# Mixing-matrix loads moved to the head of a step, and kernel sums moved from GpSimd to VectorE, in the projection stage of a fused convolution, LoRA and attention kernel

## The chip, the cores and the metric

The kernel runs on one core of a Trainium2 chip. The metric is the device time of one execution in microseconds (us); lower is better. Engines are named TensorE (PE in the rows; PEld is its weight load), VectorE (DVE), ScalarE (ACT), GpSimd (POOL) and SyncE (SP). SyncE, ScalarE and GpSimd issue DMAs.

## What is computed

Input `x` has 32 samples of 128 channels by 2048 positions, in float32. Four parts follow each other; the change lies in the second and third.

```python
x = x + L0_ffn(L0_cond(x, cond), ...)     # grouped 9-tap convolution, then
                                          # conv @ kernel(2048x2048) + bias + LoRA terms
z = L1_cond(x, cond)                      # z[b] = agg_w[b](128x128) @ x[b] + agg_b[b]
out = x + L1_ffn(z, ...)                  # router, top 8 of 512 slots, gate
# with
agg_w = einsum('bk,koi->boi', att, weight)   # the "mixing matrix" of a sample
```

## The kernel before

Three stages run one after the other: `front` (convolution and all that is prepared from the small inputs), `project` (the 2048x2048 product, the LoRA terms, and z) and `attend`. The change touches `project` alone.

**The product.** A float32 product is made of three float32r products: each operand is split into a high part (ScalarE copies it, lines 935 and 941) and a remainder (VectorE subtracts, lines 1010 and 1016), and TensorE adds high*high, high*low and low*high. Two samples at a time are multiplied with a Strassen-like scheme of seven products (`PHASES = 7`) in place of eight, so sums of kernel blocks (T1 to T4) are needed as operands.

**Groups and steps.** Four sample pairs and one half of the 2048 columns make a group; there are 8 groups (numbered 0 to 7), groups 0 to 3 for the first half of the columns and 4 to 7 for the second. A group has 7 phases of 4 steps, 28 steps; in all 224. A step (`product`, line 1139) is 24 products of 128x512 on TensorE with one pair's operand; four steps share one kernel tile, so a new one begins at steps 0, 4, 8 and so on of a group. TensorE takes the tile in quarters and waits for each quarter's remainder (`k_lo`). The remainders of the first three quarters are made in the steps before; that of the fourth quarter at the head of the tile's own first step (`kernel_low(f, 3)`). VectorE also adds each step's result to y (`add`, line 1049).

**The z part.** When a sample's y is ready (at the steps listed in `FIN`, three apart, which run over into the next group), its mixing matrix `ag` is split with it (`y_high`, ScalarE line 956; `y_low`, VectorE lines 1057 and 1058), TensorE makes z two steps on (line 1125), and one step later ScalarE copies z out (line 969) and VectorE takes statistics and adds z to y (`z_use`, lines 1064 to 1067). GpSimd then stores y+z to memory (`store`, line 881, tensor `scr_yz`). `ag` has two buffers.

**The kernel sums.** Those of the first half of the columns are made in `front`. Those of the second half are made during groups 0 to 3 by GpSimd in 32 pieces of 128x128 (tile `tq`): four loads (`sums_load`, line 889), four operations (`sums`, lines 894 to 899), four stores (line 902). One set of buffers serves all pieces, so the loads of a piece wait until the stores of the piece before have landed (`t_st`).

**What sets the order.** Every engine runs its own list in program order, and the loops over `s` write this list. GpSimd's loop (line 910) puts behind each other, in a step: loads of the adapter's rows at steps 0 and 5 of a group (lines 847 to 860), the piece's loads, the store of yz, the load of the matrix of the sample that is ready two steps on, and the piece's operations and stores. Whatever waits in this list holds all that stands behind it.

Of the kernel before, what the change touches and what calls it, by code (L numbers as in the profile page):

```python
# [34 lines left out]
ALU = mybir.AluOpType  # L35
# [618 lines left out]
def project(nc, ps, a, scr, y_at, k_hi_t, k_lo_t, k_raw, a_hi_t, a_lo_t, a_raw, st_all, z0, z_at, wts, wraw):  # L654
# [8 lines left out]
    NFIN = 8 * NGRP  # L663
    with ExitStack() as ctx:
# [30 lines left out]
        tq = over("tq", [P, 8, P], F32, z_at)  # L695
# [48 lines left out]
        def use_at(slot):  # L744
# [4 lines left out]
            for m in fin_at(slot - 3):  # L749
                if m < NFIN - 8:  # L750
                    yield m

        def sample_of(m):

            g, k = divmod(m, 8)
            return g, k % 4, k < 4, 2 * (GP * (g % (NGRP // 2)) + k % 4) + (k < 4), g // (NGRP // 2)
# [82 lines left out]
        def _(pool):  # L839
# [48 lines left out]
                    for h in range(2):  # L888
                        pool.dma_start(tq[:, 2 * kh + h, :], kernel_block(a, 1, kh, h)[:, c // 4, d]).then_inc(t_in, 16)

            def sums(c):
                d = slice(c % 4 * P, (c % 4 + 1) * P)
                pool.wait_ge(t_in, 64 * (c + 1))
                pool.tensor_tensor(tq[:, 4, :], tq[:, 3, :], tq[:, 1, :], ALU.subtract).then_inc(t_ok, 1)
                pool.wait_ge(t_ok, 4 * c + 1)
                pool.tensor_tensor(tq[:, 1, :], tq[:, 1, :], tq[:, 0, :], ALU.subtract).then_inc(t_ok, 1)
                pool.tensor_tensor(tq[:, 5, :], tq[:, 4, :], tq[:, 0, :], ALU.add).then_inc(t_ok, 1)
                pool.wait_ge(t_ok, 4 * c + 3)
                pool.tensor_tensor(tq[:, 6, :], tq[:, 2, :], tq[:, 5, :], ALU.subtract).then_inc(t_ok, 1)
                pool.wait_ge(t_ok, 4 * c + 4)  # L900
                for o, t in ((T2, 5), (T3, 4), (T4, 6), (T1, 1)):
                    pool.dma_start(scr["kt"][1, o].rearrange("p (k d) -> p k d", k=KH)[:, c // 4, d],
                                   tq[:, t, :]).then_inc(t_st, 16)
# [5 lines left out]
            load_ag(1)  # L909
            for s in range(NSTEP + 4):  # L910
                g, rel = min(s // STEPS_G, NGRP - 1), s % STEPS_G
                if s < NSTEP:
                    if rel == 0:
                        load_ax(g, 0)
                        load_b(g)
                    if rel == 5:
                        load_ax(g, 1)
                if rel == 12 and g == NGRP // 2 - 1:
                    pool.wait_ge(biased, 8 * (g + 1))
                    load_bias(1)  # L920
                if s >= 8 and s % 3 == 2 and (s - 8) // 3 < 32:
                    sums_load((s - 8) // 3)
                for m in use_at(s):
                    store(m)
                for m in fin_at(s + 2):
                    if m >= 2:
                        load_ag(m)
                if s >= 10 and s % 3 == 1 and (s - 10) // 3 < 32:
                    sums((s - 10) // 3)

        @block.scalar
        def _(act):
# [74 lines left out]
        def _(dve):  # L1007
# [30 lines left out]
            def add(s):  # L1038
# [11 lines left out]
                if ph == 5:  # L1050
                    dve.wait_ge(added, added_by(g, 5, i) - 1)
                    dve.tensor_tensor(y, spare[i % 2][:, :], y, ALU.add).then_inc(added, 1)

            def y_low(m):
                g, i, b, n, cp = sample_of(m)
                dve.wait_ge(y_hi, m + 1)
                dve.tensor_tensor(agl[:, :], ag[m % 2][:, :], agh[:, :].bitcast(F32), ALU.subtract)
                dve.tensor_tensor(yl[:, :], y_of(g, i, b), yh[:, :].bitcast(F32), ALU.subtract).then_inc(y_lo, 1)
# [18 lines left out]
            for s in range(NSTEP + 4):  # L1077
                g, rel = min(s // STEPS_G, NGRP - 1), s % STEPS_G
                f, i = s // GP, s % GP
                if s < NSTEP and i == 0 and f:  # L1080
                    kernel_low(f, 3)
                if 0 < s <= NSTEP:
                    add(s - 1)
                if s < NSTEP:
                    if s + 2 < NSTEP:
                        low(s + 2)
                    if s < 3:
                        for j in ((0, 1), (2,), (3,))[s]:
                            x_bias(0, j, 0)
                    if i and f + 1 < NSTEP // GP:  # L1090
                        kernel_low(f + 1, i - 1)
                    if rel in (3, 8):
                        ax_add(g, rel // 8)
                    if rel in (4, 9):
                        ax_low(g, rel // 9)
                    if rel in (5, 6):
                        b_low(g, rel - 5)
                    for j in range(GP):
                        if rel == ((2, 5, 8, 11) if g else (8, 9, 10, 11))[j]:
                            x_bias(g, j, 1)  # L1100
                        if rel == (14, 17, 20, 23)[j] and g + 1 < NGRP:
                            x_bias(g + 1, j, 0)
                for m in fin_at(s):
                    y_low(m)
                for m in use_at(s):
                    z_use(m)
                if s == NSTEP:
                    weights_low(0)
                    weights_low(1)
                if s == NSTEP + 1:  # L1110
                    weights_low(2)
                    weights_low(3)
# [640 lines left out]
```

## Time and profile before

| what | value |
|---|---|
| time, median of 3 runs (lowest to highest) | 2651.13 us (2650.28 to 2651.15) |
| the profiled execution's own time | 2651.41 us |
| its span from the first to the last instruction | 2649.7 us |
| TensorE busy | 2493.8 us, 94% |
| VectorE busy | 1861.9 us, 70% |
| ScalarE busy | 1063.9 us, 40% |
| GpSimd busy | 548.2 us, 21% |
| mean granted clock of TensorE, share of full speed | 0.962 |

The projection stage goes from 490.7 us to about 1983 us of the span. Idle time of an engine counts only where TensorE waits in its turn. A group's start is the start of its first product (line 1160) in the timeline of TensorE.

### The profile page before, as it was taken

How to read it: one execution, taken by the hardware profiler on the slowest of the kernel's cores; microseconds unless marked ns; L12 is line 12 of the kernel's file. 1: busy time of each engine (PE TensorE's matmuls, PEld its weight loads, DVE VectorE, ACT ScalarE, POOL GpSimd, SP SyncE). 2: the span in 40 equal slices, each digit the busy share in tenths (PEclk: the TensorE clock that was granted, in tenths of full speed). 3: DMA queues.
4: the chain of work that ended last, by engine and by line, in shares of the span. 5: the costliest groups of instructions: out<-in, count | busy, mean ns of one | idle time of the engine just before them, and what ended most of it. 6: DMA issues, size and time to landing. Idle time of an engine off the chain costs nothing. (4 is left out here: it accounts for less than half of the span.)

```text
span 2649.7 us, 36654 instructions
## 1 busy us (share of the span) xinstructions
PE 2493.8 (94%) x13455; PEld 2160.4 (82%) x13455; DVE 1861.9 (70%) x2763; ACT 1063.9 (40%) x1477; POOL 548.2 (21%) x880
## 2 busy tenths in 40 slices
PE   6899999899999999679999999999969999999998
PEld 5779999788788787568788887888858999999997
DVE  4466998766776775566867767768675767767766
ACT  2233444333444443334444444444443444444443
POOL 0010443242554544442101102011011000000000
PEclk8789999899999999789999999999988999999999
DMA  5787999776877877567867768668564444444343
GB/s 196 223 289 250 379 384 389 264 254 221 295 272 255 295 260 247 187 212 236 280 252 252 264 230 289 233 231 290 204 227 160 150 163 164 149 164 163 147 166 119
DMA packets 194248, 623.11 MB, mean 235 GB/s; under 512 B 27176, under 2 KB 37904, under 8 KB 180272
## 3 DMA queue, kind: packets, MB, share of 16 engines
q1 hardware_dynamic: 139248, 412.35, 44.9%
q0 software_dynamic: 41056, 142.03, 15.9%
q10 hardware_dynamic: 13824, 67.12, 6.2%
q8 instruction: 76, 1.25, 0.2%
q14 instruction: 44, 0.36, 0.0%
HBM read 434.33 MB, written 186.55 MB: 234 GB/s over the span
## 5 line engine op out<-in xcount | busy, mean ns | idle before, releaser
L1160 PE MATMUL bank<-kh,proj_ah 128*128 128x512 f32 x1072 | 429.9, 401 | 33.1 <-DVE kl L1016 17.9
L1160 PE MATMUL bank<-kl,proj_ah 128*128 128x512 f32 x1072 | 428.0, 399 | 0.0
L1160 PE MATMUL bank<-kh,proj_al 128*128 128x512 f32 x1072 | 427.3, 399 | 0.0
L1322 PE MATMUL bank<-wts,att_zh 128*128 128x288 f32 x2048 | 364.8, 300 | 0.6 <-DVE att_zl L1507 0.6
L1160 PE MATMUL bank<-kh,ah 128*128 128x512 f32 x720 | 286.0, 397 | 25.1 <-DVE kl L1016 10.6
L1322 PEld LDWEIGHTS bank<-wts,att_zh 128*128 128x128 f32 x2048 | 301.2, 190 | 3.7 <-DVE att_zl L1507 1.0
L1160 PE MATMUL bank<-kh,al 128*128 128x512 f32 x720 | 285.5, 397 | 0.0
L1160 PE MATMUL bank<-kl,ah 128*128 128x512 f32 x720 | 285.2, 396 | 0.0
L1160 PEld LDWEIGHTS bank<-kh,proj_ah 128*128 128x128 f32 x1072 | 204.2, 190 | 87.0 <-DVE kl L1016 21.7
L1016 DVE TENSOR_TENSOR kl<-kr,kh 128x1024 fp32r<-128x1024 f32 x220 | 272.7, 1246 | 0.5
L1160 PEld LDWEIGHTS bank<-kh,proj_al 128*128 128x128 f32 x1072 | 204.0, 190 | 50.1
L1160 PEld LDWEIGHTS bank<-kl,proj_ah 128*128 128x128 f32 x1072 | 204.3, 191 | 49.2
L941 ACT ACTIVATE kh<-kr 128x1024 fp32r<-128x1024 f32 x220 | 224.7, 1045 | 34.9 <-DMA kr<-in_kernel 23.4
L1010 DVE TENSOR_TENSOR proj_al<-proj_ar,proj_ah 128x1024 fp32r<-128x1024 f32 x134 | 164.6, 1228 | 92.5 <-ACT proj_ah L935 92.5
L1322 PE MATMUL bank<-wts,att_zl 128*128 128x288 f32 x1024 | 220.8, 297 | 0.0
L969 ACT ACTIVATE proj_zo<-bank,proj_zb 128x512 f32<-128x512 f32 x128 | 80.7, 682 | 334.0 <-PE bank L1125 334.0
L935 ACT ACTIVATE proj_ah<-proj_ar 128x1024 fp32r<-128x1024 f32 x134 | 140.2, 1050 | 160.8 <-DMA proj_ar<-scr_ca 158.7
L1049 DVE TENSOR_TENSOR proj_ya<-bank,proj_ya 128x512 f32<-128x512 f32 x128 | 88.3, 690 | 152.0 <-PE bank L1160 150.7
L335 PE MATMUL bank<-fr_Th,fr_xh 128*128 128x384 f32 (+1 forms) x512 | 175.0, 342 | 18.0 <-DVE fr_xl L530 18.0
L1160 PEld LDWEIGHTS bank<-kh,ah 128*128 128x128 f32 x720 | 137.3, 191 | 59.1 <-issue 14.9
L1419 ACT ACTIVATE att_zh<-bank 128x512 fp32r<-128x512 f32 x128 | 76.1, 594 | 270.8 <-PE bank L1309 270.6
L1322 PEld LDWEIGHTS bank<-wts,att_zl 128*128 128x128 f32 x1024 | 165.8, 190 | 0.0
(248 smaller groups left out, 4960.8 us busy)
## 6 DMA issues: line engine op xcount, KB each, us to landing
proj_ar<-scr_ca SPq DMA_DIRECT2D x134, 512.0 KB, 4.9
kr<-scr_kt SPq DMA_DIRECT2D x124, 512.0 KB, 6.4
kr<-in_kernel SPq DMA_DIRECT2D x92, 512.0 KB, 5.3
ar<-scr_ca SPq DMA_DIRECT2D x88, 512.0 KB, 5.1
fr_xb<-in_xph SPq DMA_DIRECT2D x32, 1024.0 KB, 8.8
scr_ca<-fr_sums SPq DMA_DIRECT2D x16, 2048.0 KB, 13.1
scr_z<-proj_zo ACTq DMA_DIRECT2D x64, 512.0 KB, 4.6
att_yz<-scr_yz POOLq DMA_DIRECT2D x32, 1024.0 KB, 5.1
```

Source lines behind the costliest of these rows:

```text
L335: pe.matmul(out[:, o], lhs[:, g, c], rhs[:, g, d, :].rearrange("p d o -> p (d o)"), start=(s == 1 and lhs is xh and rhs is Th), stop=False ...
L935: act.activation(a_hi_t[s % NSLOT][:, :, :], a_raw[s % NSLOT][:, :, :], ACT.Copy).then_inc(a_hi, 1)
L941: act.activation(k_hi_t[f % 2][:, k, :], k_raw[f % 2][:, k, :], ACT.Copy).then_inc(k_hi, 1)
L969: copy = act.activation(zo[m % 2][:, h * BANK:(h + 1) * BANK], z_ps[h][:, :], ACT.Identity, bias=zb[:, n:n + 1])
L1010: dve.tensor_tensor(a_lo_t[s % NSLOT][:, :, :], a_raw[s % NSLOT][:, :, :], a_hi_t[s % NSLOT][:, :, :].bitcast(F32), ALU.subtract).then_inc ...
L1016: dve.tensor_tensor(k_lo_t[f % 2][:, k, :], k_raw[f % 2][:, k, :], k_hi_t[f % 2][:, k, :].bitcast(F32), ALU.subtract).then_inc(k_lo, 1)
L1049: dve.tensor_tensor(y, (spare[i % 2] if ph == 4 else chain[i])[:, :], y, ALU.add).then_inc(added, 1)
L1160: mm = pe.matmul(out[:, :], lhs[s % NSLOT][:, kc, :], rhs[f % 2][:, kc, :], start=(ph in (0, 4, 5) and kc == 0 and lhs is a_hi_t and rhs i ...
L1322: mm = pe.matmul(u_ps[h][:, 0:HW], lhs[:, k, :], wts[:, k, w, h * HW:(h + 1) * HW], start=(k == 0 and lhs is zh and w == 0), stop=(k == KC ...
L1419: act.activation(zh[:, T4 * j:T4 * (j + 1), :], t_ps[j % 2][:, :].rearrange("p (k c) -> p k c", c=P), ACT.Copy).then_inc(z_hi, 1)
```

## The change

- `load_ag` is called at the head of a step, ahead of everything else in GpSimd's list, and for the sample that is ready four steps on (two in the last group), by the new `matrix_at`. Before it was called behind the store, for two steps on.
- The four operations of a piece move from GpSimd to VectorE, to the end of a step, behind `z_use`. GpSimd keeps the loads and the stores, which now wait for VectorE.
- The pieces' loads are at steps 9, 12, 15 and so on of the program, the operations and stores at steps 11, 14, 17 and so on; before, loads at 8, 11, 14 and operations with stores at 10, 13, 16.

```diff
+        def matrix_at(slot):
+            for m in fin_at(slot + 2):
+                if m >= NFIN - 8:
+                    yield m
+            for m in fin_at(slot + 4):
+                if 2 <= m < NFIN - 8:
+                    yield m
...
-            def sums(c):
+            def sums_store(c):
                 d = slice(c % 4 * P, (c % 4 + 1) * P)
-                pool.wait_ge(t_in, 64 * (c + 1))
-                pool.tensor_tensor(tq[:, 4, :], tq[:, 3, :], tq[:, 1, :], ALU.subtract).then_inc(t_ok, 1)
-                pool.wait_ge(t_ok, 4 * c + 1)
-                pool.tensor_tensor(tq[:, 1, :], tq[:, 1, :], tq[:, 0, :], ALU.subtract).then_inc(t_ok, 1)
-                pool.tensor_tensor(tq[:, 5, :], tq[:, 4, :], tq[:, 0, :], ALU.add).then_inc(t_ok, 1)
-                pool.wait_ge(t_ok, 4 * c + 3)
-                pool.tensor_tensor(tq[:, 6, :], tq[:, 2, :], tq[:, 5, :], ALU.subtract).then_inc(t_ok, 1)
                 pool.wait_ge(t_ok, 4 * c + 4)
                 for o, t in ((T2, 5), (T3, 4), (T4, 6), (T1, 1)):
                     pool.dma_start(scr["kt"][1, o].rearrange("p (k d) -> p k d", k=KH)[:, c // 4, d],
                                    tq[:, t, :]).then_inc(t_st, 16)
...
             for s in range(NSTEP + 4):
                 g, rel = min(s // STEPS_G, NGRP - 1), s % STEPS_G
+                for m in matrix_at(s):
+                    load_ag(m)
...
-                if s >= 8 and s % 3 == 2 and (s - 8) // 3 < 32:
-                    sums_load((s - 8) // 3)
+                if s >= 9 and s % 3 == 0 and (s - 9) // 3 < 32:
+                    sums_load((s - 9) // 3)
                 for m in use_at(s):
                     store(m)
-                for m in fin_at(s + 2):
-                    if m >= 2:
-                        load_ag(m)
-                if s >= 10 and s % 3 == 1 and (s - 10) // 3 < 32:
-                    sums((s - 10) // 3)
+                if s >= 11 and s % 3 == 2 and (s - 11) // 3 < 32:
+                    sums_store((s - 11) // 3)
...
+            def sums(c):
+                dve.wait_ge(t_in, 64 * (c + 1))
+                dve.tensor_tensor(tq[:, 4, :], tq[:, 3, :], tq[:, 1, :], ALU.subtract).then_inc(t_ok, 1)
+                dve.wait_ge(t_ok, 4 * c + 1)
+                dve.tensor_tensor(tq[:, 1, :], tq[:, 1, :], tq[:, 0, :], ALU.subtract).then_inc(t_ok, 1)
+                dve.tensor_tensor(tq[:, 5, :], tq[:, 4, :], tq[:, 0, :], ALU.add).then_inc(t_ok, 1)
+                dve.wait_ge(t_ok, 4 * c + 3)
+                dve.tensor_tensor(tq[:, 6, :], tq[:, 2, :], tq[:, 5, :], ALU.subtract).then_inc(t_ok, 1)
...
                 for m in use_at(s):
                     z_use(m)
+                if s >= 11 and s % 3 == 2 and (s - 11) // 3 < 32:
+                    sums((s - 11) // 3)
```

How the lists change is shown at two places. The first is GpSimd's list in group 3, from one store of yz to the next, in the kernel before. `scr_yz` is the store, `proj_tq` the piece, `scr_kt` the place of the kernel sums in memory, `proj_ag` the matrix.

```order
L881 DMA scr_yz<-proj_yb 128x1024 [waits proj_yz_st,proj_yz_out]
L894 TENSOR_TENSOR proj_tq<-proj_tq 128x128 [waits proj_t_in]
L896 TENSOR_TENSOR proj_tq<-proj_tq 128x128 [waits proj_t_ok]
L897 TENSOR_TENSOR proj_tq<-proj_tq 128x128
L899 TENSOR_TENSOR proj_tq<-proj_tq 128x128 [waits proj_t_ok]
L902 DMA scr_kt<-proj_tq 128x128 [waits proj_t_ok]
L902 DMA scr_kt<-proj_tq 128x128 x3
L889 DMA proj_tq<-in_kernel 128x128 [waits proj_t_st]
L889 DMA proj_tq<-in_kernel 128x128 x3
L873 DMA proj_ag<-scr_agg 128x128 [waits proj_ag_in,proj_y_lo]
L881 DMA scr_yz<-proj_ya_4924 128x1024 [waits proj_yz_st,proj_yz_out]
```

The same stretch of GpSimd's list in the changed kernel:

```order
L890 DMA scr_yz<-proj_yb 128x1024 [waits proj_yz_st,proj_yz_out]
L904 DMA scr_kt<-proj_tq 128x128 [waits proj_t_ok]
L904 DMA scr_kt<-proj_tq 128x128 x3
L882 DMA proj_ag<-scr_agg 128x128 [waits proj_ag_in,proj_y_lo]
L898 DMA proj_tq<-in_kernel 128x128 [waits proj_t_st]
L898 DMA proj_tq<-in_kernel 128x128 x3
L890 DMA scr_yz<-proj_ya_4924 128x1024 [waits proj_yz_st,proj_yz_out]
```

The four operations are gone, and the matrix stands ahead of the wait for the stores' landing (`proj_t_st`) and not behind it.

The second place is VectorE's list in group 1, from the z part of step 7 to the fourth kernel remainder of step 8. Before:

```order
L1058 TENSOR_TENSOR proj_yl<-proj_ya_4924,proj_yh 128x1024
L1064 BN_STATS proj_st<-proj_zo 128x6 [waits proj_z_out]
L1064 BN_STATS proj_st<-proj_zo 128x6
L1065 TENSOR_TENSOR proj_yb<-proj_yb,proj_zo 128x1024
L1067 TENSOR_SCALAR st_all<-proj_st 128x12 [waits proj_stats]
L1016 TENSOR_TENSOR kl_50<-kr_52,kh_54 128x1024 [waits proj_k_hi,proj_kept]
L1049 TENSOR_TENSOR proj_ya<-bank,proj_ya 128x512 [waits proj_biased,proj_quarter]
```

In the changed kernel:

```order
L1067 TENSOR_TENSOR proj_yl<-proj_ya_4924,proj_yh 128x1024
L1073 BN_STATS proj_st<-proj_zo 128x6 [waits proj_z_out]
L1073 BN_STATS proj_st<-proj_zo 128x6
L1074 TENSOR_TENSOR proj_yb<-proj_yb,proj_zo 128x1024
L1076 TENSOR_SCALAR st_all<-proj_st 128x12 [waits proj_stats]
L1057 TENSOR_TENSOR proj_tq<-proj_tq 128x128 [waits proj_t_in,proj_kept]
L1059 TENSOR_TENSOR proj_tq<-proj_tq 128x128 [waits proj_t_ok]
L1060 TENSOR_TENSOR proj_tq<-proj_tq 128x128
L1062 TENSOR_TENSOR proj_tq<-proj_tq 128x128 [waits proj_t_ok]
L1017 TENSOR_TENSOR kl_50<-kr_52,kh_54 128x1024 [waits proj_k_hi]
L1050 TENSOR_TENSOR proj_ya<-bank,proj_ya 128x512 [waits proj_biased,proj_quarter]
```

The piece, with its wait for the loads (`proj_t_in`), stands right ahead of the remainder (`kl`).

## Rows read from the trace of the kernel before

**Rows 1.** Windows, groups 0 to 6: stretch, us, busy (count) by engine, clock, DMA.
```profile
490.70:657.82 167.12, 167.12 (x710) 135.34 (x711) 109.83 (x113) 63.75 (x67) 60.94 (x106) 0.98 0.75 252
657.82:840.51 182.69, 178.14 (x753) 143.44 (x752) 133.29 (x150) 77.70 (x92) 92.92 (x151) 0.97 0.80 272
840.51:1021.07 180.56, 177.24 (x754) 143.08 (x752) 133.44 (x151) 77.61 (x92) 90.95 (x148) 0.98 0.80 275
1021.07:1247.62 226.55, 187.59 (x753) 148.38 (x752) 134.24 (x151) 76.97 (x92) 87.21 (x132) 0.90 0.64 216
1247.62:1424.27 176.65, 174.46 (x754) 141.13 (x753) 129.90 (x150) 77.67 (x92) 21.26 (x40) 1.00 0.74 253
1424.27:1598.83 174.56, 174.16 (x754) 141.10 (x752) 129.81 (x150) 77.73 (x92) 21.27 (x40) 1.00 0.75 256
1598.83:1776.80 177.97, 175.89 (x754) 142.26 (x752) 129.80 (x150) 77.72 (x92) 21.28 (x40) 0.99 0.73 250
```

**Rows 2.** Waits, 1000 to 1215 us: total us, times, longest.
```profile
ACT proj_agh L956 <- DMA proj_ag<-scr_agg: 77.2, 7, 15.7
```

**Rows 3.** Timelines of GpSimd, ScalarE and TensorE, one round in group 3.
```profile
1129.79 0.54 POOL L881 DMA_DIRECT2D scr_yz<-proj_ya  x1 [12.71 <-DVE proj_ya L1065]
...
1136.24 2.17 POOL L902 DMA_DIRECT2D scr_kt<-proj_tq  x4 [0.29 <-POOL proj_tq L899]
1143.47 2.12 POOL L889 DMA_DIRECT2D proj_tq<-in_kernel  x4 [5.05 <-DMA scr_kt<-proj_tq]
1145.58 0.53 POOL L873 DMA_DIRECT2D proj_ag<-scr_agg  x1
1148.77 0.31 ACT L956 ACTIVATE proj_agh<-proj_ag 128x128 fp32r<-128x128 f32 x1 [15.18 <-DMA proj_ag<-scr_agg]
1152.38 0.77 PE L1160 MATMUL bank<-kh,proj_ah 128*128 128x512 f32 x1 [2.89 <-DVE proj_al L1010]
1157.32 0.54 POOL L881 DMA_DIRECT2D scr_yz<-proj_ya  x1 [10.68 <-DVE proj_ya L1065]
```

**Rows 4.** The same timelines, steps 5 to 8 of group 4.
```profile
1282.32 0.57 POOL L860 DMA_DIRECT2D proj_axr<-scr_ax  x1
...
1286.68 0.56 POOL L873 DMA_DIRECT2D proj_ag<-scr_agg  x1
1293.13 0.31 ACT L956 ACTIVATE proj_agh<-proj_ag 128x128 fp32r<-128x128 f32 x1 [3.64 <-DMA proj_ag<-scr_agg]
1302.79 0.50 PE L1160 MATMUL bank<-kh,ah 128*128 128x512 f32 x1 [2.19 <-DVE kl L1016]
```

**Rows 5.** Waits of GpSimd, 520 to 1210 us.
```profile
POOL proj_tq L889 <- DMA scr_kt<-proj_tq: 134.0, 30, 7.1
POOL scr_kt L902 <- POOL proj_tq L899: 9.2, 31, 0.3
```

**Rows 6.** The tile tq: durations in ns (least, median, most), and landings of its DMAs.
```profile
L894 POOL TENSOR_TENSOR proj_tq<-proj_tq x32: 453/804/1409, 535.7 to 1199.1; 128x128 f32<-128x128 f32 x32
DMA to landing us min/median/max: 1.8/4.0/8.0
```

**Rows 7.** Windows, steps 7 and 8 of group 5.
```profile
1467.15:1472.75 5.60, 5.60 (x25) 4.50 (x24) 3.35 (x5) 4.90 (x6) 0.00 (x0) 1.00 0.81 264
1472.75:1479.01 6.26, 5.86 (x25) 4.43 (x24) 6.23 (x8) 0.15 (x1) 1.09 (x2) 1.00 0.97 346
```

**Rows 8.** Groups by line, VectorE, 1255 to 1900 us: busy us, mean ns, idle before.
```profile
L1057 DVE TENSOR_TENSOR proj_agl<-proj_ag,proj_agh 128x128 fp32r<-128x128 f32 x30 | 8.6, 287 | 0.1
```

**Rows 9.** Timelines of VectorE and TensorE, steps 7 and 8 of group 5.
```profile
1467.35 0.69 DVE L1049 TENSOR_TENSOR proj_ya<-bank,proj_ya 128x512 f32<-128x512 f32 x1 [1.37 <-PE bank L1160]
1470.09 1.23 DVE L1010 TENSOR_TENSOR proj_al<-proj_ar,proj_ah 128x1024 fp32r<-128x1024 f32 x1 [2.05 <-ACT proj_ah L935]
...
1476.23 1.23 DVE L1016 TENSOR_TENSOR kl<-kr,kh 128x1024 fp32r<-128x1024 f32 x1
1477.51 0.50 PE L1160 MATMUL bank<-kh,proj_ah 128*128 128x512 f32 x1 [0.40 <-DVE kl L1016]
```

**Rows 10.** DMA issues on the page: KB each, median us from issue to landing.
```profile
scr_yz<-proj_yb POOLq DMA_DIRECT2D x32, 512.0 KB, 5.7
```

## The prediction

> **What bounds the kernel now.** I read the projection stage group by group, since the change touches nothing else. A group is 28 steps; each step begins with the first of its 24 products on TensorE. The view of windows cut at the groups' first products [rows 1] shows the same product count (753 or 754) in groups 1 to 6, so their lengths should be alike. They are not: group 5 takes 174.56 us and keeps TensorE busy for 174.16 of it, while group 3 takes 226.55 with 187.59 busy, at a granted clock of 0.90. So TensorE is the bound where nothing is late, and the difference to group 5 is waiting.
>
> Next I asked what the engines of group 3 wait for. ScalarE stands 77.2 us in 7 waits on the load of the mixing matrix (ag) [rows 2]. The timelines of one such round [rows 3] show why. GpSimd stores a sample at 1129.79, then makes a piece of kernel sums for 5.6 us, issues its four stores at 1136.24, waits 5.05 us for them to land, issues four loads at 1143.47, and only then, at 1145.58, the matrix. ScalarE, which has stood for 15.18 us, copies the matrix at 1148.77; its next operand split and VectorE's are late with it, and TensorE gets its product at 1152.38. The next sample's store is at 1157.32: a round of 27.5 us. Without that delay three steps take 174.56 * 3/28 = 18.7 us. The round closes on itself: the store waits for z, z waits for the matrix, and the matrix stands behind the sums that follow the store before.
>
> A smaller form of this stands in every later group [rows 4]: eight loads of the adapter's rows (axr, axt), from 1282.32 on 0.55 us apart, are issued ahead of the matrix at 1286.68; ScalarE waits 3.64 us, and TensorE 2.19 us at step 8's kernel remainder (kl).
>
> **The sum.** Terms 1 and 2 are what the waits cost; the rest is what the change may give back.
>
> 1. *Matrix no longer late behind sums.* In the new order of GpSimd's queue the matrix stands ahead of the piece's loads and is asked for two steps earlier. In the bad stretch it then follows only four stores of 0.54 us. From there to its use are some four steps, 4/28 of 174.56 = 24.9 us; issue and landing, with four stores (2.17 us, [rows 3]) and the longest landing of a transfer of the same 64 KB (8.0 us, [rows 6]), take under 11. I count the whole excess over group 5: group 1 8.13, group 2 6.00, group 3 51.99, group 4 2.09, group 6 3.41 us [rows 1], 71.6 in all.
> 2. *Step 8 of every group (steps count from 0).* In group 5 it takes 6.26 us, step 7, with the same products, 5.60 [rows 7]. The matrix of that step is now asked for before the eight loads, so these 0.66 us go too, in seven groups: 4.6 us. Together 76.2.
> 3. *VectorE's new work.* A piece is four subtractions or additions of 128x128; the same size and kind takes 287 ns (agl, [rows 8]), so 1.15 us, and two waits for its own results. GpSimd's wait for its own result is 0.3 us (9.2 over 31, [rows 5]). Bounds 1.15 and 1.75 us; I take 1.3, as most of GpSimd's wait there is its own start. 32 pieces are 42 us on an engine busy for 133 of 183 us in group 1; it lies beside TensorE except where VectorE is late for TensorE. That place is step 8's kernel remainder. In group 5 [rows 9] it ends at 1477.46 and TensorE waited 0.40 us, so it was due at 1477.06. VectorE had lost 2.05 us to the late matrix one step before; without it the remainder ends at 1475.41, with 1.65 us to spare. In group 1 a piece stands right ahead of that remainder (order rows above): 0.35 left, or a loss of 0.1 at the upper bound. In groups 2 and 3 the piece stands one and two steps further ahead, and VectorE's own idle 1.37 us at step 7 [rows 9] takes it. I take 0.5 us lost.
> 4. *The loop of a piece.* GpSimd's queue now has a wait for VectorE (t_ok) and VectorE one for the loads (t_in). Behind GpSimd's stand the next matrix and the yz store; behind VectorE's stands everything that feeds TensorE. The loop runs: stores issued 0.3 + 2.17, landing 134.0/31 = 4.3 on average and 7.1 at the longest, loads issued 2.12, landed 4.0 at the median and 8.0 at the longest [rows 3, 5, 6]: 12.9 us, at the longest 19.7. It has three steps, 18.7 us (17.9 in group 0, 167.12 * 3/28). Typical pieces fit with 5 us of room. Two rounds do not have that room: at the heads of groups 2 and 3 the sixteen loads of adapter rows (16 * 0.55 = 8.8 us by the spacing in [rows 4]) fall into the loop, and 4.3 of them lie beside the landing: 17.4 us typically. I take 2.4 us lost in all; the bounds are 0 and, with every piece at the longest, 31 * (19.7 - 18.7) = 31.
> 5. *Edits with nothing on the path.* GpSimd's four operations a piece go, about 5.6 us [rows 3] of its queue, which nobody waits for any more. The front stage, the attention stage and the bytes moved are unchanged. In the last group the matrix now goes ahead of the store of the same step; ScalarE needs it, and the store has no early user: nothing.
>
> 76.2 - 0.5 - 2.4 = 73.3. The profiled execution took 2651.41 us (span 2649.7 and 1.7 around it), 0.28 above the median of the runs, 2651.13: 2651.4 - 73.3 = **2578**.
>
> **A rule weighed.** The loop hangs on GpSimd issuing DMAs while VectorE works more. The rows show an issue of 0.54 us (four in 2.17) in stretches where VectorE is busy for 73% of the time [rows 1, 3]. The Trainium skill, "SBUF — State Buffer", section "SBUF: two separate sides", holds that a VectorE operation which takes both ports keeps GpSimd from writing descriptors until it ends. By that rule the loop would stretch and the third rival below would come true; the issue times of this trace show no such stretch so far.
>
> **The rivals.**
>
> *Part of it given back in the loop.* In groups 0 and 1 the 512 KB store of yz is issued just ahead of the stores of eight pieces, on the same queue. If these must wait for a whole landing of it, 5.7 us [rows 10], the loop is 18.6 us there, and 25.4 at the longest: 0.7 to 7.5 over the three steps of group 0, 4.1 in the middle. TensorE's room at its tightest step is 1.65 us (term 3), so each of the eight costs some 2.5 us: 20 us, 2598. Against it: the kernel before had the same transfers on that queue, and its stores of pieces landed 7.1 us after their issue at the latest [rows 5].
>
> *The matrix is still late.* It stands behind four stores that wait for VectorE. If that took the place of the old wait in group 3, only groups 1, 2, 4 to 7 would gain, 24 us: 2627. Against it speaks the 24.9 us of term 1.
>
> *Slower: GpSimd's issues held by VectorE.* The place is the eight issues of a piece's loop. If each waits out one VectorE operation of 1.23 us [rows 9], the loop is 12.9 + 8 * 1.23 = 22.7 us, 4.0 over three steps, and 31 loops take 124 us: 2578 + 124 = 2702. It decides from the loop at which the gain is used up, 18.7 + 73.3/31 = 21.1 us. For it: GpSimd's own compute did slow down beside VectorE (a piece's first operation took 0.45 to 1.41 us, [rows 6]). Against it: the issues did not.
>
> **How the numbers follow.** Forecast (2573 to 2586) 0.62, given back in part (2586 to 2606) 0.24, matrix still late (2606 to 2645) 0.06, loop long enough to eat the gain (about 2651) 0.02, slower 0.06. The low end is term 4 and 3 at nothing, 2575, less 2 for what group 5 itself may still lose; the high end takes in the first rival up to 2605. Outside are 0.06 of the matrix, 0.08 of the loop and a remainder, under 2 in 10. The likeliest case's own range is 2573 to 2586. A measurement of this kernel can tell about 0.2%, 5.3 us, from no change: faster 0.92, same 0.02, slower 0.06.
>
> **What would show each step.** Right: groups 1 to 6 all within 2 us of 174; ScalarE's waits for ag gone but for the last group's first; granted clock 0.99 or 1.00 in group 3; the four tq operations on VectorE near 1.3 us a piece; GpSimd's issues still 0.54. Wrong: VectorE idle before its first tq operation on a load (loop too long), a longer step 8 in group 1 than 6.3 us (term 3), or ScalarE still waiting for ag in group 3 (term 1).

## The result, and the profile after

The changed kernel takes 2588.03 us (median of four runs, 2584.83 to 2591.04) against 2651.14 of the kernel before on the same chip: a ratio of 0.9758, 95% interval 0.9741 to 0.9775. The forecast was 2578. The profiled execution took 2591.04 us, with a span of 2589.4.

The view of windows of the changed kernel, cut at the first products of groups 0 to 6 (columns as in [rows 1]):

```profile
492.74:659.84 167.10, 167.03 (x710) 134.97 (x711) 113.63 (x137) 63.97 (x67) 41.35 (x78) 0.98 0.75 249
659.84:838.37 178.53, 175.89 (x754) 142.26 (x753) 139.25 (x187) 77.62 (x92) 62.17 (x117) 0.99 0.82 279
838.37:1016.83 178.46, 176.18 (x753) 142.21 (x752) 139.34 (x190) 77.61 (x92) 59.16 (x112) 0.99 0.82 278
1016.83:1194.36 177.53, 174.20 (x753) 141.04 (x752) 137.10 (x179) 77.48 (x92) 54.01 (x102) 1.00 0.80 277
1194.36:1368.52 174.16, 174.16 (x754) 141.18 (x752) 129.90 (x150) 77.74 (x92) 21.25 (x40) 1.00 0.75 257
1368.52:1542.41 173.89, 173.89 (x753) 141.18 (x752) 129.91 (x150) 77.85 (x92) 21.27 (x40) 1.00 0.76 257
1542.41:1716.99 174.58, 174.34 (x753) 141.11 (x752) 129.72 (x150) 77.60 (x92) 21.24 (x40) 1.00 0.75 255
```

Group 3 falls by 49.0 us, from 226.55 to 177.53, and its clock is back at 1.00. The seven groups together fall from 1286.10 to 1224.25, that is 61.85 us; the front stage, whose code is unchanged, ends 2.04 us later (492.74 against 490.70), and the rest gains 0.49 (2589.4 - 1716.99 against 2649.7 - 1776.80). That is the 60.3 us between the two spans. Most of what is missing to the forecast stands in groups 1 to 3: each is 3.6 to 4.6 us longer than group 5. These groups make 26 of the 32 pieces; group 0 makes the other six, and its 167.10 us are not longer than without pieces (167.48 in e3 below).

ScalarE no longer waits for the matrix in group 3 ([rows 2] had 77.2 us there); over the projection the view of waits shows

```profile
ACT proj_agh L957 <- DMA proj_ag<-scr_agg: 9.0, 6, 5.2
DVE proj_tq L1057 <- DMA proj_tq<-in_kernel: 12.2, 6, 5.4
PE bank L1171 <- DVE kl L1017: 8.5, 4, 3.3
POOL proj_tq L898 <- DMA scr_kt<-proj_tq: 143.1, 30, 12.5
```

(total us, times, longest). Of the 9.0 us, 5.2 are the last group's first and 1.8 a later one there. The second row is new: VectorE waits for a piece's loads. The third is where it reaches TensorE. The fourth answers to [rows 5]: the longest wait for stores to land is 12.5 us, where it was 7.1.

Two places show how. At the head of group 2, in the timelines of GpSimd, VectorE and TensorE:

```profile
838.83 0.56 POOL L869 DMA_DIRECT2D proj_axr<-scr_ax  x1 [3.63 <-PE bank L1171]
...
841.15 0.29 DVE L1062 TENSOR_TENSOR proj_tq<-proj_tq 128x128 f32<-128x128 f32 x1
...
846.57 0.49 POOL L859 DMA_DIRECT2D proj_braw<-in_lbS  x1
847.05 2.19 POOL L904 DMA_DIRECT2D scr_kt<-proj_tq  x4
861.71 1.59 POOL L898 DMA_DIRECT2D proj_tq<-in_kernel  x3 [12.46 <-DMA scr_kt<-proj_tq]
867.65 0.29 DVE L1057 TENSOR_TENSOR proj_tq<-proj_tq 128x128 f32<-128x128 f32 x1 [5.41 <-DMA proj_tq<-in_kernel]
868.71 1.22 DVE L1017 TENSOR_TENSOR kl<-kr,kh 128x1024 fp32r<-128x1024 f32 x1
869.99 0.79 PE L1171 MATMUL bank<-kh,ah 128*128 128x512 f32 x1 [2.29 <-DVE kl L1017]
```

A piece is done on VectorE at 841.44, but its stores stand behind sixteen adapter loads in GpSimd's list and go out at 847.05; GpSimd then waits 12.46 us for them to land. The next piece's loads go out at 861.71, VectorE waits 5.41 us for them right ahead of step 4's kernel remainder, and TensorE 2.29 us for that. At the head of group 3 the piece's loads themselves stand behind the sixteen:

```profile
1019.29 0.56 POOL L869 DMA_DIRECT2D proj_axr<-scr_ax  x1
...
1027.54 1.64 POOL L898 DMA_DIRECT2D proj_tq<-in_kernel  x3
...
1039.83 0.29 DVE L1057 TENSOR_TENSOR proj_tq<-proj_tq 128x128 f32<-128x128 f32 x1 [4.32 <-DMA proj_tq<-in_kernel]
...
1073.04 0.50 PE L1171 MATMUL bank<-kh,proj_ah 128*128 128x512 f32 x1 [3.33 <-DVE kl L1017]
```

Here VectorE waits in step 3 of the group and TensorE pays in step 8 (9.3 us long). Between the two, ScalarE waits 5.66 us for VectorE's adapter sum (axr), VectorE 2.79 us for the operand that ScalarE copies late for it, and from 1048.98 on VectorE is busy without a break up to the remainder that TensorE waits for. The third place is steps 8 and 9 of group 1, 8.7 and 8.2 us. There VectorE had waited 1.66 us for a piece's loads three steps before, and ScalarE 4.13 us for a kernel quarter and 5.19 us for an operand.

Not all of the loss is waiting. In groups 1 to 3 TensorE is idle for 8.3 us (534.52 less 526.26 busy), and its products take 4.3 us longer than the 521.95 us that they take where nothing is late (e3 below). Soon after TensorE's waits of 2.64 us in group 1 and 2.29 us in group 2, the granted clock fell to 0.50, the lower of its two levels (1.2 of 2.4 GHz); after the 3.33 us in group 3 it stayed at 1.00. In step 9 of group 1 (717.15 to 725.36) TensorE does not wait at all and takes 8.21 us, where e3 has 6.99.

```profile
716.40:719.80 3.40, 3.40 (x10) 2.63 (x9) 3.40 (x5) 2.17 (x3) 0.15 (x1) 0.50 1.03 404
870.00:873.40 3.40, 3.40 (x8) 2.72 (x9) 3.34 (x5) 0.00 (x0) 1.22 (x3) 0.50 0.90 241
717.15:725.36 8.21, 8.21 (x32) 6.55 (x30) 5.14 (x6) 4.59 (x7) 2.65 (x5) 0.84 0.80 298
```

### The profile page after: what moved, and what is told of

Same layout as the page of the kernel before. It is cut to its first block and busy times, and to the rows that moved or that the text cites. A ratio compares the mean times of both kernels' runs of the same rounds, so it can differ in the third digit from the quotient of the medians.

```text
span 2589.4 us, 36660 instructions
## 1 busy us (share of the span) xinstructions
PE 2474.0 (96%) x13455; PEld 2148.8 (83%) x13455; DVE 1883.2 (73%) x2891; ACT 1064.9 (41%) x1477; POOL 432.7 (17%) x752
## 5 line engine op out<-in xcount | busy, mean ns | idle before, releaser
L1171 PE MATMUL bank<-kh,proj_ah 128*128 128x512 f32 x1072 | 424.6, 396 | 3.4 <-DVE kl L1017 3.3
L1017 DVE TENSOR_TENSOR kl<-kr,kh 128x1024 fp32r<-128x1024 f32 x220 | 267.1, 1220 | 0.4
## 6 DMA issues: line engine op xcount, KB each, us to landing
scr_ca<-fr_sums SPq DMA_DIRECT2D x16, 2048.0 KB, 12.6
```

The source lines that it names most:

```text
L1017: dve.tensor_tensor(k_lo_t[f % 2][:, k, :], k_raw[f % 2][:, k, :], k_hi_t[f % 2][:, k, :].bitcast(F32), ALU.subtract).then_inc(k_lo, 1)
L1171: mm = pe.matmul(out[:, :], lhs[s % NSLOT][:, kc, :], rhs[f % 2][:, kc, :], start=(ph in (0, 4, 5) and kc == 0 and lhs is a_hi_t and rhs i ...
```

## The experiments

The front stage's end differs by up to 5.6 us between the profiled runs below (489.96 to 495.57), with the same code, so totals a few us apart are not told apart by their ratios. The groups' lengths are less disturbed, but they come from one profiled execution of each run; the changed kernel has two (12.57 and 13.68 us lost). Without pieces, groups 1 to 3 take 174.04 + 174.06 + 173.85 = 521.95 us; "loss" below is what the three take above that. It is 67.85 for the kernel before [rows 1] and 12.57 for the changed kernel. Ratios are to the kernel before, with their intervals. The theory at this point: the matrix load's place brings the gain, and the pieces' new loop through VectorE gives some 13 us back.

| run | ratio | groups 1, 2, 3 (us) | loss |
|---|---|---|---|
| e1_matrix_only | 0.9755 [0.9731, 0.9779] | 178.88, 174.06, 174.86 | 5.85 |
| e2_sums_only | 0.9959 [0.9942, 0.9977] | 212.48, 185.13, 177.79 | 53.45 |
| e3_no_sums | 0.9728 [0.9707, 0.9749] | 174.04, 174.06, 173.85 | 0 |
| e4_ops_only | 0.9736 [0.9715, 0.9756] | 174.57, 174.07, 173.84 | 0.53 |
| e5_after_again | 0.9771 [0.9752, 0.9791] | 179.49, 177.90, 178.24 | 13.68 |
| e6_free_loop | 0.9763 [0.9744, 0.9783] | 175.84, 178.20, 180.08 | 12.17 |
| e7_adapter_last | 0.9749 [0.9730, 0.9769] | 176.69, 174.06, 177.96 | 6.76 |
| e8_shift_one | 0.9777 [0.9758, 0.9795] | 179.05, 178.06, 177.82 | 12.98 |
| e9_transfers_only | 0.9765 [0.9743, 0.9787] | 174.68, 179.03, 174.70 | 6.46 |
| e10_free_adapter | 0.9751 [0.9738, 0.9764] | 175.34, 175.10, 174.68 | 3.17 |
| e11_pieces_away | 0.9740 [0.9727, 0.9754] | 174.04, 174.06, 173.85 | 0.00 |

**The two halves apart.** e1, the matrix alone, on the kernel before (matrix_at as in the change):

```diff
                 g, rel = min(s // STEPS_G, NGRP - 1), s % STEPS_G
+                for m in matrix_at(s):
+                    load_ag(m)
...
-                for m in fin_at(s + 2):
-                    if m >= 2:
-                        load_ag(m)
```

> The matrix load goes to the head of a step, four steps ahead; the kernel sums stay on GpSimd in their old slots. Theory A (the place of the matrix load carries the gain, and the pieces' new loop through VectorE gives some 13 us of it back): the pieces no longer touch VectorE, so steps 8 and 9 of group 1, step 4 of group 2 and step 8 of group 3 fall back to about 6.2 us each, and the time is 2572 to 2582 us, below the changed kernel's 2588. Rival B (both halves are needed: with the sums in GpSimd's queue, a loop of about 18.5 us a piece against 18.7 for three steps, 27 us at the heads of groups 2 and 3, GpSimd falls behind and the matrix comes late again): ScalarE's waits for ag in group 3 come back in part, 2595 to 2627 us.

It took 2581.22 us where the kernel before took 2644.3: the whole gain, so rival B falls, at least within the interval. In the groups it loses 5.85 us, 6.7 less than the changed kernel; 4.8 of them are group 1, where step 8 takes 9.4 us, which theory A had not expected. There no piece is on VectorE; ScalarE had waited 6.62 us for a kernel quarter three steps before (why is shown with e9).

e2, the sums alone, on the changed kernel:

```diff
-                for m in matrix_at(s):
-                    load_ag(m)
...
                 for m in use_at(s):
                     store(m)
+                for m in fin_at(s + 2):
+                    if m >= 2:
+                        load_ag(m)
```

> The kernel sums go to VectorE with the pieces' loads and stores in their new slots; the matrix load goes back behind the store of yz, two steps ahead. Theory A: the matrix stands behind the pieces' loads, which wait for the stores before them to land, and behind the adapter loads, so ScalarE waits for ag in groups 0 to 2 and at step 7 of each group; group 3's closed round is broken all the same, as the new slots put the load ahead of the stores there: 2597 to 2615 us. Rival B (the place of the matrix load is all, the sums' place nothing): group 3 stays above 215 us, 2630 to 2650 us. Rival C (the sums' place is all): within 0.2% of the changed kernel, 2583 to 2593 us.

It took 2635.17 us. Theory A had the places (group 3 is cured, the waits come earlier) but not the size, and rival B had the size for the wrong reason: the round moved to group 1. The windows of groups 1 to 3, and the wait at its worst:

```profile
657.23:869.71 212.48, 183.38 (x753) 145.26 (x752) 138.94 (x187) 77.00 (x92) 62.14 (x117) 0.94 0.71 235
869.71:1054.84 185.13, 178.94 (x754) 144.21 (x753) 139.29 (x190) 77.72 (x92) 59.73 (x113) 0.97 0.79 267
1054.84:1232.63 177.79, 174.38 (x754) 141.11 (x752) 137.05 (x179) 77.60 (x92) 53.50 (x101) 1.00 0.81 276
```

```profile
705.52 0.54 POOL L890 DMA_DIRECT2D scr_yz<-proj_yb  x1 [13.92 <-DVE proj_yb L1075]
706.78 2.13 POOL L904 DMA_DIRECT2D scr_kt<-proj_tq  x4 [0.72 <-DVE proj_tq L1063]
708.90 0.57 POOL L869 DMA_DIRECT2D proj_axr<-scr_ax  x1
...
713.62 2.17 POOL L898 DMA_DIRECT2D proj_tq<-in_kernel  x4 [0.36 <-DMA scr_kt<-proj_tq]
715.78 0.53 POOL L882 DMA_DIRECT2D proj_ag<-scr_agg  x1
723.04 0.31 ACT L958 ACTIVATE proj_agh<-proj_ag 128x128 fp32r<-128x128 f32 x1 [16.36 <-DMA proj_ag<-scr_agg]
```

The matrix stands behind the store of yz, a piece's stores, eight adapter loads and a piece's loads, and ScalarE waits 16.36 us. So it is the matrix's place behind other work that closes the round; moving the sums off GpSimd only changes the group in which it closes.

**What the pieces cost.** e3 drops them; e4 keeps only their operations. In both, the second half uses the first half's sums.

```diff
-                if s >= 9 and s % 3 == 0 and (s - 9) // 3 < 32:
-                    sums_load((s - 9) // 3)
...
-                if s >= 11 and s % 3 == 2 and (s - 11) // 3 < 32:
-                    sums_store((s - 11) // 3)
...
-            return scr["kt"][cp, o].rearrange("p (k d) -> p k d", k=KH)
+            return scr["kt"][0, o].rearrange("p (k d) -> p k d", k=KH)
...
-                    if f == PHASES * NGRP // 2 + 1:
-                        sp.wait_ge(t_st, 64 * 32)
```

This is common to both; e3 also drops VectorE's call of sums(c), and e4 has besides

```diff
+                if s == 9:
+                    sums_load(0)
...
-                dve.wait_ge(t_in, 64 * (c + 1))
+                dve.wait_ge(t_in, 64)
```

> The changed kernel without any piece: the loads, the four operations and the stores of the kernel sums of the second half are left out, and the second half uses the sums of the first half in their place. Theory A (what the changed kernel lacks to a stall-free projection is the pieces' doing): no ScalarE wait for ag but the last group's first, no load wait on VectorE, groups 1 to 6 each 173.9 to 174.8 us, 2573 to 2578 us. Rival (the lost time of groups 1 to 3 comes from the adapter loads or the clock): groups 1 to 3 keep 177 to 178.5 us, 2585 to 2590 us.

> The changed kernel with the four VectorE operations of each of the 32 pieces in their places, but without their transfers: one piece is loaded at the start, the operations run on it 32 times, nothing is stored, and the second half uses the sums of the first half. Theory A (late loads make VectorE late): two of the three places go, step 4 of group 2 and step 8 of group 3; steps 8 and 9 of group 1 keep at most half of their 5 us, as two pieces stand ahead of the remainder there: 2574 to 2581 us, within 4 us of the kernel without pieces. Rival B (VectorE's own 1.2 to 1.7 us a piece is the cost, the load waits are covered by its idle time): all three places stay and the time is that of the changed kernel, 2585 to 2590 us.

Without pieces each group has its stall-free length: the loss is the pieces' doing. With VectorE's 32 pieces but no transfers, 0.53 us are lost, all in group 1:

```profile
662.48:837.05 174.57, 174.33 (x753) 141.16 (x752) 139.21 (x187) 77.63 (x92) 21.24 (x40) 1.00 0.76 256
837.05:1011.12 174.07, 174.07 (x754) 141.24 (x753) 139.16 (x190) 77.69 (x92) 21.25 (x40) 1.00 0.76 257
1011.12:1184.96 173.84, 173.84 (x753) 141.26 (x752) 137.05 (x179) 77.72 (x92) 21.78 (x41) 1.00 0.77 260
```

VectorE's busy time (third engine column, 139.21) is that of the changed kernel (139.25). So VectorE's work alone is covered, and rival B falls: the loss needs the pieces' transfers.

e9 keeps the transfers and drops the operations; what it stores for the second half are the loaded blocks.

```diff
-                pool.wait_ge(t_ok, 4 * c + 4)
-                for o, t in ((T2, 5), (T3, 4), (T4, 6), (T1, 1)):
+                pool.wait_ge(t_in, 64 * (c + 1))
+                for o, t in ((T2, 0), (T3, 2), (T4, 3), (T1, 1)):
...
-                if s >= 11 and s % 3 == 2 and (s - 11) // 3 < 32:
-                    sums((s - 11) // 3)
```

> The changed kernel with the pieces' loads and stores but without their operations: VectorE does not touch the pieces, and what is stored for the second half's sums are the loaded blocks themselves. Theory A (two causes: VectorE waits for late piece loads, and beside the pieces' transfers the operands and kernel quarters of SyncE's queue land late, as a kernel quarter did by 5.2 us in group 3 with the adapter loads issued last): part of the 13 us stays, groups 1 and 3 at 175 to 177.5, group 2 at 174 to 176, all three together 2 to 7 us above 522.0. Rival B (the transfers harm only through VectorE's waiting for them): groups 1 to 3 each 173.8 to 174.6, as in the kernel without pieces, ratio 0.9725 to 0.974.

The three groups lose 6.46 us though VectorE never waits for a piece, so there is a second way to lose time; but 5 of them are in group 2, which theory A had at 2 at most. There ScalarE waited for a kernel quarter, and TensorE paid two steps later:

```profile
871.06 1.06 ACT L942 ACTIVATE kh<-kr 128x1024 fp32r<-128x1024 f32 x1 [7.10 <-DMA kr<-scr_kt]
...
891.10 0.80 PE L1169 MATMUL bank<-kh,proj_ah 128*128 128x512 f32 x1 [3.23 <-DVE kl L1017]
```

Over groups 1 to 3 ScalarE's waits for kernel quarters out of scr_kt, first in e3 and then in e9, are

```profile
ACT kh L936 <- DMA kr<-scr_kt: 2.2, 2, 1.8
```

```profile
ACT kh L942 <- DMA kr<-scr_kt: 13.7, 3, 7.1
```

Theory A put this to transfers that land slowly beside the pieces'. For the quarter of group 2 the trace shows another reason: it was asked for late. At step 3 of a group SyncE's list waits for a store of yz to land (line 817), loads that buffer (yb) anew, and only then asks for the four kernel quarters of step 8. In e3, where group 2 starts at 835.85, the timelines of GpSimd and SyncE show

```profile
850.53 0.57 POOL L888 DMA_DIRECT2D scr_yz<-proj_yb  x1 [5.98 <-DVE proj_yb L1068]
859.25 0.33 SPq L793 DMA_DIRECT2D proj_yb<-in_x  x1
859.68 2.17 SPq L790 DMA_DIRECT2D kr<-scr_kt  x4
```

and in e9, where it starts at 834.93,

```profile
857.62 1.60 POOL L898 DMA_DIRECT2D proj_tq<-in_kernel  x3 [11.80 <-DMA scr_kt<-proj_tq]
...
861.84 0.54 POOL L890 DMA_DIRECT2D scr_yz<-proj_yb  x1
865.05 0.33 SPq L793 DMA_DIRECT2D proj_yb<-in_x  x1
865.48 2.09 SPq L790 DMA_DIRECT2D kr<-scr_kt  x4
```

GpSimd stands 11.80 us on the landing of a piece's stores, which went out behind sixteen adapter loads. So the store of yz goes out 26.9 us into the group where it was 14.7, and the quarters are asked for 30.5 us into it where it was 23.8; the first lands in 5.6 us, against 5.7 in e3. The changed kernel has the same chain in group 2 (store at 865.93, quarters at 869.52, a wait of 7.70 us on ScalarE), and e1 in group 1 (store 25.0 us into the group, quarters 29.9). So the wait for a landing in GpSimd's list does harm on two paths: the next piece comes late for VectorE, and the kernel quarters come late for ScalarE.

Slower landing is there too, and is the smaller part: over groups 1 to 3 the 48 quarters out of scr_kt land after 6.6 us at the median in e3 and 7.5 in e9. The Trainium skill, "DMA: Bandwidth & Descriptors", section "Issuing engines are not separate DMA queues", says that DMAs of the different issuing engines share the same 16 DMA engines and interleave; the trace agrees by these medians, as the quarters are issued by SyncE and the pieces by GpSimd.

**Remedies.** e5 is the changed kernel once more; e6 lets a piece's loads go without the landing of the stores before; e7 issues the adapter loads last in a step; e8 moves each piece's three parts one step later.

e6:

```diff
-                if c:
-                    pool.wait_ge(t_st, 64 * c)
...
-                for o, t in ((T2, 5), (T3, 4), (T4, 6), (T1, 1)):
+                for o, t in ((T2, 5), (T3, 4), (T4, 6), (T1, 7)):
...
                 dve.wait_ge(t_in, 64 * (c + 1))
+                if c:
+                    dve.wait_ge(t_st, 64 * c)
...
-                dve.tensor_tensor(tq[:, 1, :], tq[:, 1, :], tq[:, 0, :], ALU.subtract).then_inc(t_ok, 1)
+                dve.tensor_tensor(tq[:, 7, :], tq[:, 1, :], tq[:, 0, :], ALU.subtract).then_inc(t_ok, 1)
```

e7:

```diff
-                if s < NSTEP:
-                    if rel == 0:
-                        load_ax(g, 0)
-                        load_b(g)
-                    if rel == 5:
-                        load_ax(g, 1)
...
                     sums_store((s - 11) // 3)
+                if s < NSTEP:
+                    if rel == 0:
+                        load_ax(g, 0)
+                        load_b(g)
+                    if rel == 5:
+                        load_ax(g, 1)
```

e8 (the loads likewise, to s >= 10 and s % 3 == 1, and the stores as the operations):

```diff
-                if s >= 11 and s % 3 == 2 and (s - 11) // 3 < 32:
-                    sums((s - 11) // 3)
+                if s >= 12 and s % 3 == 0 and (s - 12) // 3 < 32:
+                    sums((s - 12) // 3)
```

> The changed kernel once more, beside the next three on the same chip. Theory A: the lost time is set by the order of the queues, so the same three places come back: step 8 of group 1, step 4 of group 2 and step 8 of group 3 each above 8 us, groups 1 to 3 at 177.5 to 178.6 us, ratio 0.974 to 0.978. Rival (chance landings): other places, or groups 1 to 3 differ by more than 2 us from the first look.

> The changed kernel, but the loads of a piece no longer wait for the stores of the piece before to land: the fourth result goes to a free slot of the tile instead of back into a loaded one, and VectorE waits for the landing before it writes results. Theory A (the loop of a piece is what makes loads late): group 2 falls from 178.5 to 174 to 175 us, as the loads of its late piece go out some 10 us earlier; VectorE's wait of 1.7 us for loads in group 1 goes, and group 1 falls to 175 to 177; group 3 stays at 177 to 178, since its late loads stand behind sixteen adapter loads in GpSimd's list and not behind a landing. Ratio 0.973 to 0.975, some 5 to 7 us under the changed kernel. Rival B (contention of the transfers themselves makes the loads late): nothing changes, groups 1 to 3 within 1 us of the changed kernel.

> The changed kernel, but in each step GpSimd issues the adapter's loads behind a piece's loads, the store of yz and a piece's stores instead of ahead of them. Theory A (the sixteen adapter loads in the list make the pieces late at the heads of groups 2 and 3): groups 2 and 3 both fall to 174 to 175 us, group 1 stays at 178 to 179; ratio 0.973 to 0.975, some 7 us under the changed kernel. Rival B (the adapter rows come late instead, as they are asked for up to 5 us later at the head of group 2 and VectorE adds them at step 3): a wait for axr or braw on VectorE or ScalarE takes the place, group 2 stays above 177 us.

> The changed kernel with the pieces' loads, operations and stores one step later each; the loop has its three steps as before. Theory A (where a piece stands against the step's remainder, and which step the adapter loads fall into, decide): in group 1 the piece stands behind the remainder of step 8 instead of ahead of it, so that step falls by 1.1 to 1.5 us and group 1 to 176 to 178 us; at the head of group 2 the piece's stores come due after the adapter loads, group 2 falls to 174 to 175.5; at the head of group 3 the stores now stand behind the adapter loads and the loads of the next piece come late instead, group 3 stays at 176 to 179. Ratio 0.973 to 0.976. Rival B (the number of pieces decides, not their place): groups 1 to 3 together lose the same 13 us, ratio 0.975 to 0.978.

In e5 the loss comes back (13.68 us), at steps 8 and 9 of group 1 and step 8 of group 3 as before; in group 2 it is spread over steps 4 and 8 (7.4 and 7.5 us). e6 took most of group 1's loss but not group 2's, and group 3 rose to 180.08: VectorE's waits for loads fell from 12.2 us in 6 to 4.7 in 2, 4.4 of them in group 3, where step 8 took 10.6. In group 2 ScalarE now waited 4.76 us for a kernel quarter and step 8 took 9.0. There the store of yz went out in time, 14.7 us into the group, but landed after 10.9 us (8.7 in e3), and the first quarter after 7.6 (5.7). One lateness took the place of the other. e7 cured group 2 and, which theory A had not expected, took 2 to 3 us from group 1, but did not cure group 3, where ScalarE waited 5.25 us for a kernel quarter and step 8 took 9.5 (that this wait alone does it is not shown: e10 has one of 4.63 us at the same place, and its step 8 takes 6.4); that is not the wait for axr that rival B named (1.1 us, once). e8 did nothing: its loss is the changed kernel's, and theory A was wrong. In group 1 no piece stands right ahead of step 8's remainder any more, and the step took 9.4 us; but VectorE had waited 4.22 us for a piece's loads five steps before, so the run moved the late round and does not tell what the piece's place alone is worth. Rival B, that the number of pieces decides, had e8's size; e11 speaks against it.

e10 is e6 and e7 together; e11 is e6 with the pieces kept out of the first steps of groups 1 to 3.

```diff
+    PIECES = (*range(11, 28, 2), *range(38, 55, 2), *range(66, 83, 2), *range(94, 103, 2))
...
-                if s >= 9 and s % 3 == 0 and (s - 9) // 3 < 32:
-                    sums_load((s - 9) // 3)
+                if s == 9:
+                    sums_load(0)
...
-                if s >= 11 and s % 3 == 2 and (s - 11) // 3 < 32:
-                    sums_store((s - 11) // 3)
+                if s in PIECES:
+                    c = PIECES.index(s)
+                    sums_store(c)
+                    if c < 31:
+                        sums_load(c + 1)
...
-                if s >= 11 and s % 3 == 2 and (s - 11) // 3 < 32:
-                    sums((s - 11) // 3)
+                if s in PIECES:
+                    sums(PIECES.index(s))
```

> Both remedies in one: a piece's loads without the wait for the landing of stores, and the adapter loads issued last in a step. Theory A (two causes): VectorE's waits for piece loads fall under 2 us, group 1 at 174 to 176.5, group 2 at 174 to 174.6, group 3 keeps 1 to 3 us through a late kernel quarter or operand; ratio 0.973 to 0.9745. Rival B (one cause, VectorE's waiting): groups 1 to 3 all within 0.6 us of 174.1, ratio 0.9725 to 0.9735.

> The free loop again, and the pieces moved away from the first steps of a group: VectorE makes them at every second step from 11 to 27 in group 0 and from the tenth step on in groups 1 to 3 (nine, nine and five), each piece's loads go out right behind the stores of the piece before, and none is under way while the adapter's rows are loaded and VectorE splits them. Theory A (late transfers cost time only where VectorE has no room, at steps 4 to 9 of a group): all of groups 1 to 3 at 173.8 to 175, VectorE may wait for loads without a TensorE wait behind it; ratio 0.972 to 0.974, the best so far and within 3 us of the kernel without pieces. Rival B (a piece every second step makes its loads late anywhere, and VectorE's wait reaches TensorE there): new steps of over 8 us in the second half of groups 0 to 2, ratio 0.975 or more.

Both together leave 3.17 us (groups 1 and 2 at step 8, 6.7 and 6.6 us; VectorE waits 0.9 us once); group 2, at 175.10, is above what theory A gave it, and rival B's 0.6 us does not hold either. e11 leaves nothing:

```profile
656.93:830.97 174.04, 174.04 (x754) 141.16 (x752) 138.60 (x187) 77.73 (x92) 62.36 (x118) 1.00 0.83 285
830.97:1005.03 174.06, 174.06 (x754) 141.15 (x752) 138.50 (x187) 77.64 (x92) 59.51 (x113) 1.00 0.82 283
1005.03:1178.88 173.85, 173.85 (x754) 141.18 (x753) 135.11 (x171) 77.72 (x92) 42.57 (x81) 1.00 0.80 277
```

```profile
DVE proj_tq L1061 <- DMA proj_tq<-in_kernel: 9.2, 4, 3.3
```

These are the lengths of the kernel without pieces, with all 32 pieces made, and with TensorE busy throughout. VectorE still waits 9.2 us for loads, and nobody pays for it: in the later steps of a group it has room. At 2575.62 us this is the best version, in its groups 12.6 us under the changed kernel; the intervals of the two ratios overlap (its own up to 0.9754, the changed kernel's from 0.9741, and from 0.9752 in e5), so the groups carry this, not the totals. e11 changes two things at once, the free loop and the steps, and does not tell their shares.

## Why the prediction was right, and where it was not

*Terms 1 and 2 were right.* The matrix is in time, to within 0.5 us, in every group but the last, where two samples wait 5.2 and 1.8 us; group 3's clock is back; groups 4 and 5 are at 174.16 and 173.89, where group 5 of before less step 8's 0.66 us gave 173.9. e1 and e2 show that the matrix's place does it.

*Term 4 was mis-sized: 2.4 us, measured some 12.* Terms 3 and 4 together stood at 2.9 us over 3 * (174.56 - 0.66) = 521.7 in groups 1 to 3; these take 534.52, 12.8 more. That is 9.9 of the 12.9 us by which the profiled execution missed the forecast's 2578.1; 2.0 are the front stage, 0.7 group 6. The step named two of the three late rounds, the heads of groups 2 and 3, and not the one in group 1, which loses 4.5 us. It priced them with landings of 7.1 and 8.0 us at the longest, taken from the kernel before, and counted 4.3 us of the adapter loads as hidden beside a landing; in the changed order the stores stand behind the sixteen loads, and GpSimd waited 12.46 us for them to land. The term also followed this wait to VectorE alone. It says that the store of yz stands behind it, but not that SyncE's list waits for that store ahead of the kernel quarters: e9 loses 6.5 us without any piece on VectorE, 5 of them in group 2 on this path. And it counted waiting only, where 4.3 of the 12.57 us are products that take longer, most of them in two stretches of 3.4 us at half the clock. The sign that the prediction gave for this step, VectorE idle before its first tq operation on a load, came: 12.2 us in six waits. e4 (0.53) and e9 (6.46) make 7.0 us; the other 5.6 come only when transfers and operations are both there, and how they divide between VectorE's waits for loads and its operations beside late quarters is not settled.

*Term 3 was right in size, with its 0.5 us, as far as the operations alone go.* A piece takes VectorE 1.14 us (560.80 to 561.94), just under the lower bound, and e4, without transfers, lost 0.53 us in group 1. The profile of the changed kernel alone would have blamed this term, since a piece stands right ahead of the remainder of step 8 there; the prediction had even named the longer step 8 as its sign. The sign was not specific.

*The rivals.* "Given back in the loop" came true in its size (2598 was its figure, 2588 the time), but not from the eight pieces it named: of those behind a store of yz two in group 1 were late, by 1.66 and 0.30 us, and the late pieces of groups 2 and 3 stood behind adapter loads. "The matrix is still late" did not happen here, and did in e2. "GpSimd's issues held by VectorE" did not happen: the 128 load issues and the 128 store issues of the pieces take 537 and 540 ns at the median and at most 582.

## What to carry to other kernels

A load with a near deadline belongs at the head of its queue's step, ahead of everything that waits; that edit alone (e1) brought the gain. Background work that crosses queues is priced by the landing of its transfers in the order they will have, not by landings read from the old order, and followed through everything that waits for its queue: here the store of yz, for which SyncE's list waits ahead of the kernel quarters. Keep it away from the steps in which the engines that feed the critical one have no room: e11 makes the same 32 pieces at no cost in other steps.

## What the runs showed of the hardware

A VectorE subtraction of two tiles and a GpSimd subtraction slow each other when they overlap. In e1, where GpSimd still subtracts, the timelines show three of its operations at 0.47 to 0.48 us and the fourth, beside VectorE's, at 1.33, and VectorE's remainder at 1.49 beside it, where it has a mean of 1.22 in the changed kernel:

```profile
707.75 0.47 POOL L906 TENSOR_TENSOR proj_tq<-proj_tq 128x128 f32<-128x128 f32 x1
708.30 1.33 POOL L908 TENSOR_TENSOR proj_tq<-proj_tq 128x128 f32<-128x128 f32 x1
...
709.22 1.49 DVE L1024 TENSOR_TENSOR kl<-kr,kh 128x1024 fp32r<-128x1024 f32 x1
```

VectorE's addition to y, one input of which is TensorE's result (bank), does not do this: at 776.15 GpSimd's L906 took 0.46 us beside it (776.04 to 776.73), and the next one, at 776.69, took 1.49 beside a subtraction of two tiles.

The Trainium skill, "SBUF — State Buffer", section "Who interferes with whom", has it that a VectorE instruction with two SBUF inputs contends with a GpSimd instruction that reads SBUF and not with one that only writes it. The trace agrees on the first. On the second it shows only that the issues of DMAs on GpSimd kept their 0.54 us beside the same VectorE operations.
